# Graph attention on one core: additive masks shared out anew among three engines, and the opening slots rearranged

### What does this kernel compute?

```python
h = jnp.maximum(_layernorm(x, axis=-1), 0.0)
q = (h @ Wq + bq).reshape(b, n, H, HD)
k = (h @ Wk + bk).reshape(b, n, H, HD)
v = (h @ Wv + bv).reshape(b, n, H, HD)
scores = jnp.einsum('bqhd,bkhd->bhqk', q, k) / jnp.sqrt(jnp.float32(HD))
scores = scores + (1.0 - adj)[None, None, :, :] * -1000000000.0
attn = jax.nn.softmax(scores, axis=-1)
out = jnp.einsum('bhqk,bkhd->bqhd', attn, v).reshape(b, n, d)
return x + out @ Wo + bo
```

### Which lines change?

More masks leave the mask matmul: ScalarE writes those of unit 1 in seven of eight slots (four before) and of unit 3 in two (none before), and VectorE those of unit 0 in three slots, a slot ahead. In four slots the third mask is issued in front of the first exponential. `quad` takes its banks in the order 0, 2, 3, 1 and each waits only for its own last guest. In the opening slots the second batch's h is turned in slot -1 into `ps_attn` and `ps_job` and the third batch's in slot 5 into two banks, the first transposed maxima go to `ps_prob[1]`, the loads, projections, statistics and the bias product are put at other places, GpSimd takes the low part of Wv, and there are 68 warming transposes instead of 40, and ten more at three places.

```diff
     FIRST_JOBS = {-8: ("q0", 0), -7: ("k0", 0), -6: ("q1", 0), -5: ("k1", 0), -4: ("v0", 0), -3: ("v1", 0), -2: (None, 0),
-                  -1: ("q0", 1), 0: ("k0", 1), 1: ("v0", 1), 2: ("q1", 1), 3: ("k1", 1)}
-    BIAS_SLOT = 5
+                  -1: (None, 0), 0: ("q0", 1), 1: ("k0", 1), 2: ("q1", 1), 3: ("k1", 1), 5: ("v0", 1)}
+    BIAS_SLOT = -2
...
-    SCALAR_SECOND = (1, 4, 5, 6)
-    WARM_UP = 40
+    SCALAR_SOON = (1, 4, 5, 6)
+    SCALAR_FOURTH = (1, 5)
+    SCALAR_SECOND = (1, 2, 3, 4, 5, 6, 7)
+    VECTOR_FIRST = (2, 3, 7)
+    WARM_UP = 68
+    KEEP_WARM = 10
...
-            return (j == 3 or (j == 1 and s % SLOTS not in SCALAR_SECOND) or q < 2
+            return ((j == 1 and s % SLOTS not in SCALAR_SECOND) or (j == 3 and s % SLOTS not in SCALAR_FOURTH) or q < 2
                     or s >= SLOTS * B - MAX_AHEAD)
+        def by_vector(q):
+            return not by_matrix(q) and q % G == 0 and q // G % SLOTS in VECTOR_FIRST
...
-            if s in (-4, -3):
-                return [(1, s + 4)]
+            if s in (-1, 5):
+                return [(1 + (s > 0), d) for d in range(DT)]
...
         def h_bank(b, d):
-            return ps_max[1 + d] if b == 0 else ps_max[1]
+            if b == 1:
+                return (ps_attn, ps_job)[d]
+            return ps_max[1 if b > 2 else 1 + d]
+        def turned_bank(n):
+            return ps_prob[1] if n == 0 else ps_max[1]
...
-                return [None, [-8] * TT, [-1, -1, 0, 0], [1, 1, 2, 2]][b]
+                return [None, [-8] * TT, [2] * TT, [3, 3, 4, 4]][b]
...
-                return [None, [-6, -6, -5, -5], [1, 1, 2, 2]][b]
+                return [None, [-5, -5, -4, -4], [4] * TT][b]
...
+            sp.dma_start(x_in[1][:, :, :], x_tiles[1]).then_inc(x_loaded[1], 16)
+            load_weight("v", Wv)
             sp.dma_start(adj_raw[:, :, :], adj.rearrange("(t p) k -> p t k", p=P)).then_inc(loaded["adj"], 16)
-            load_weight("v", Wv)
...
-                for its, d in halves_h(s - 1):
-                    pe.wait_ge(h_taken[d], its + 1)
-                if group_maxima(s - 1) is not None:
-                    pe.wait_ge(max_rows_ready, group_maxima(s - 1) + 1)
-                for j in range(G):
+                for j in (0, 1, 2, 3) if s < 0 else (0, 2, 3, 1):
+                    for its, d in halves_h(s - 1):
+                        if h_bank(its, d) is ps_max[j]:
+                            pe.wait_ge(h_taken[d], its + 1)
+                    if j == 1 and group_maxima(s - 1):
+                        pe.wait_ge(max_rows_ready, group_maxima(s - 1) + 1)
...
+            def seed_first(s):
+                q = s * G
+                if not 0 <= q < GROUPS * TT * G or not by_vector(q):
+                    return
+                wait(dve, probs_ready, bank_user(q) + 1)
+                dve.tensor_scalar(bank_of(q)[:, :], maskT[:, q // G % TT, :].bitcast(fp32), MASK_SCALE, None,
+                                  ALU.mult).then_inc(seeded_first, 1)
...
                 low_h(s)
+                seed_first(s + 1)
                 layer_norm(s)
...
+                soon = s % SLOTS in SCALAR_SOON
+                if soon:
+                    seed(s, 2)
                 exponential(s, 0)
-                seed(s, 2)
+                if not soon:
+                    seed(s, 2)
+                seed(s, 3)
                 exponential(s, 1)
```

More of the change, by code:

```diff
@@ L162, in gnn_attention @@
         seeded = sem("seeded")
+        seeded_first = sem("seeded_first")
         scores_done = sem("scores_done")
@@ L224, in by_matrix @@
             s, j = divmod(q, G)
-            return (j == 3 or (j == 1 and s % SLOTS not in SCALAR_SECOND) or q < 2
+            return ((j == 1 and s % SLOTS not in SCALAR_SECOND) or (j == 3 and s % SLOTS not in SCALAR_FOURTH) or q < 2
                     or s >= SLOTS * B - MAX_AHEAD)
+        def by_vector(q):
+            return not by_matrix(q) and q % G == 0 and q // G % SLOTS in VECTOR_FIRST
         def seeds(q):
-            return sum(not by_matrix(i) for i in range(q + 1))
+            return sum(not by_matrix(i) and by_vector(i) == by_vector(q) for i in range(q + 1))
         def group_summed(s):
@@ L240, in halves_h @@
                 return [(0, d) for d in range(DT)]
-            if s in (-4, -3):
-                return [(1, s + 4)]
+            if s in (-1, 5):
+                return [(1 + (s > 0), d) for d in range(DT)]
             b, d = s // SLOTS + 2, s % SLOTS - H_AT
-            return [(b, d)] if 0 <= d < DT and has(b) and b > 1 else []
+            return [(b, d)] if 0 <= d < DT and has(b) and b > 2 else []
         def h_bank(b, d):
-            return ps_max[1 + d] if b == 0 else ps_max[1]
+            if b == 1:
[3 more added lines that the diff above has]
+            return ps_prob[1] if n == 0 else ps_max[1]
         def stats_slots(b):
             if b < 4:
-                return [None, [-8] * TT, [-1, -1, 0, 0], [1, 1, 2, 2]][b]
+                return [None, [-8] * TT, [2] * TT, [3, 3, 4, 4]][b]
             return [SLOTS * (b - 4) + i for i in (6, 7, 7, 8)]
@@ L341, in store @@
                 sp.dma_start(out_tiles[b][:, tiles, :], y[:, tiles, :]).then_inc(stored, 16)
-            load_x(1)
             load_x(2)
@@ L349, in _ @@
                 stack_up(2 * b + 1)
-                if has(b + 4):
+                if has(b + 4) and b > 0:
                     load_x(b + 4)
                 stack_maxima(2 * b + 1)
+                if b == 0:
+                    load_x(4)
                 if has(b + 1):
@@ L404, in _ @@
             pool.wait_ge(minus_ready, DT)
+            inverse_deviation(1)
             pool.wait_ge(loaded["bv"], 16)
@@ L425, in residual @@
                                    c_row[:, :].unsqueeze(1).to_broadcast([P, TT, D]), ALU.add).then_inc(res_ready, 1)
-            for b in (1, 2):
-                inverse_deviation(b)
+            pool.wait_ge(split_hi_ready, 3)
+            pool.tensor_tensor(w_lo["v"][:, :, :], w_raw["v"][:, :, :], w_hi["v"][:, :, :].bitcast(fp32),
+                               ALU.subtract).then_inc(weights_ready, 1)
             for n in range(GROUPS):
@@ L438, in _ @@
                         add(n, k, j)
+                    if n == 0 and k == 1:
+                        inverse_deviation(2)
             residual(B - 1)
@@ L445, in _, with keep_warm @@
                 pe.transpose(ps_job[:, :P], ident[:, :], ident[:, :])
+            def keep_warm():
+                for _ in range(KEEP_WARM):
+                    pe.transpose(ps_prob[0][:, :P], ident[:, :], ident[:, :])
             def quad(s):
@@ L491, in attend @@
                 if n == 0 and k == 0:
-                    pe.wait_ge(job_taken["q0"], 2)
+                    pe.wait_ge(h_taken[0], 2)
                 for j in range(G):
@@ L542, in unit @@
                         pe.wait_ge(minus_ready, DT)
+                    if q == 1:
+                        pe.wait_ge(max_rows_ready, 1)
                     pe.matmul(dst[:, :], mask_diag[:, :], maskT[:, k, :], start=True, stop=False)
                 else:
-                    wait(pe, seeded, seeds(q))
+                    wait(pe, seeded_first if by_vector(q) else seeded, seeds(q))
                 pe.matmul(dst[:, :], stacks[g][:KROWS, 1, j, k * P:(k + 1) * P], stacks[g][:KROWS, 0, j, :],
@@ L554, in turn_maxima @@
                 wait(pe, max_taken, (n + 1) * TT * G)
-                guest(s, 1)
-                pe.transpose(ps_max[1][:TT * G, :P], row_max[n % DT][:, :, :].rearrange("p j t -> p (j t)"),
+                if n == 0:
+                    pe.wait_ge(maskT_ready, TT)
+                else:
+                    guest(s, 1)
+                pe.transpose(turned_bank(n)[:TT * G, :P], row_max[n % DT][:, :, :].rearrange("p j t -> p (j t)"),
                              ident[:, :]).then_inc(max_turned, 1)
@@ L560, in turn_h @@
                 for b, d in halves_h(s):
-                    guest(s, 1)
-                    if b > 0:
+                    if b == 2:
+                        guest(s, 1 + d)
+                    elif b > 2:
+                        guest(s, 1)
                         wait(pe, h_taken[1 - d], b + d)
+                    elif b == 1:
+                        pe.wait_ge(job_taken["v1"], 1)
+                        pe.wait_ge(c_ready, 1)
                     wait(pe, normed_ready, (b + 1) * TT)
@@ L583, in job @@
                         wait(pe, job_taken[before], its + 1)
-                    if s == BIAS_SLOT + 1:
-                        pe.wait_ge(c_ready, 1)
                 hi, lo = hT_hi[b % 2], hT_lo[b % 2]
@@ L619, in value_bias @@
             def value_bias():
-                pe.wait_ge(job_taken["v1"], 2)
+                pe.wait_ge(job_taken["v0"], 1)
                 pe.wait_ge(bv_wide_ready, 1)
@@ L656, in _ @@
                 unit(s, 1)
-                turn_maxima(s)
                 turn_h(s)
                 job(s, 1)
+                turn_maxima(s)
```

(23 more changed lines are left out.)

### Where does the old version spend its time?

How to read it: one execution, slowest core, us unless ns; L and a number is a source line. 1 busy time by engine, 2 the same in 40 slices (tenths; PEclk the granted TensorE clock), 3 DMA queues, 4 the chain that set the end, 5 groups by cost and what they waited for, 6 DMA issues and landing times.

```text
span 691.9 us, 13077 instructions
## 1 busy us (share of the span) xinstructions
PE 660.6 (95%) x3772; PEld 370.8 (54%) x3772; DVE 525.7 (76%) x1449; ACT 555.9 (80%) x1049; POOL 554.4 (80%) x531
## 2 busy tenths in 40 slices
PE   7769999999999999999999999999999999999798
PEld 6445555555545555555555555555555555555254
DVE  4985887878788787878878787878888777777612
ACT  5348888989888898988888898888889888778752
POOL 4218888889988888898888889888888988687882
PEclk9978999999999999999999999999999999999999
DMA  6442244644425464452536455343545423344502
GB/s 220 123 92 78 73 130 107 169 108 114 117 77 148 99 170 109 130 126 88 126 86 168 109 136 127 96 119 88 159 109 139 107 86 90 89 123 108 137 18 77
DMA packets 61061, 79.11 MB, mean 114 GB/s; under 512 B 9152, under 2 KB 35904, under 8 KB 60992
## 3 DMA queue, kind: packets, MB, share of 16 engines
q1 hardware_dynamic: 60992, 78.29, 43.5%
HBM read 19.01 MB, written 8.39 MB: 40 GB/s over the span
## 4 chain that ended last, share of the span: by engine, by line
PE 65%; issue 13%; POOL 10%; ACT 5%; DVE 4%; DMA 2%; SPq 1%; POOLq 0%; ACTq 0%
PE ps_attn L496 14%; PE ps_prob L547 12%; PE ps_job L597 10%; POOL sums L419 7%; PE ps_max L472 6%; PE ps_prob L543 5%; PE ps_job L614 5%; PE ps_max L547 4%; PE ps_max L509 3%; PE ps_job L607 3%; DVE masked_out L688 2%; ACT ps_max L856 2%; ACT probsT L843 1%; PE ps_max L567 1%; DVE hT_lo L730 1%
## 5 line engine op out<-in xcount | busy, mean ns | idle before, releaser
L688 DVE CUSTOM_DVE_ANT_0 masked_out<-ps_max,mask 128x512 f32<-128x512 f32 x512 | 323.4, 683 | 30.4 <-PE ps_max L472 30.4
L419 POOL TENSOR_TENSOR sums<-sums,probsT 128x512 f32<-128x512 f32 x248 | 310.5, 1292 | 1.2 <-ACT probsT L843 1.0
L843 ACT ACTIVATE probsT<-ps_prob 128x512 f32<-128x512 f32 x384 | 227.6, 594 | 67.3 <-PE ps_prob L547 63.5
L419 POOL TENSOR_TENSOR sums<-probsT 128x512 f32<-128x512 f32 x128 | 160.8, 1288 | 78.7 <-ACT probsT L843 78.7
L547 PE MATMUL ps_prob<-stacks 98*128 98x512 f32 x384 | 167.5, 437 | 2.6 <-ACT ps_prob L856 2.3
L496 PE MATMUL ps_attn<-probsT,v_sb 128*32 128x512 f32 x1024 | 137.2, 608 | 0.5 <-ACT probsT L843 0.5
L547 PEld LDWEIGHTS ps_prob<-stacks 98*128 98x128 f32 x384 | 72.1, 188 | 112.4 <-ACT ps_prob L856 77.1
L856 ACT ACTIVATE ps_prob<-maskT 128x512 f32<-128x512 f32 x182 | 108.8, 598 | 1.9
L543 PE MATMUL ps_prob<-maskT,mask_diag 128*128 128x512 f32 x202 | 89.6, 444 | 0.0
L843 ACT ACTIVATE probsT<-ps_max 128x512 f32<-128x512 f32 x128 | 76.9, 601 | 11.2 <-PE ps_max L547 4.5
L472 PE MATMUL ps_max<-parts 32*128 32x512 f32 x512 | 67.6, 502 | 6.9 <-DVE hT_lo L730 3.7
(11 more groups left out here) (112 smaller groups left out, 897.8 us busy)
## 6 DMA issues: line engine op xcount, KB each, us to landing
stacks<-parts SPq DMA_DIRECT2D x384, 128.0 KB, 2.4
y<-in_x_dram SPq DMA_DIRECT2D x16, 512.0 KB, 3.8
out_dram<-y SPq DMA_DIRECT2D x32, 256.0 KB, 2.5
x_in<-in_x_dram SPq DMA_DIRECT2D x15, 512.0 KB, 3.6
adj_raw<-in_adj_dram SPq DMA_DIRECT2D x1, 1024.0 KB, 8.1
stacks<-max_rows SPq DMA_DIRECT2D x64, 8.0 KB, 1.8
x_in<-in_x_dram SPq DMA_DIRECT2D x4, 128.0 KB, 2.1
wq_raw<-in_L_gnn_Wq_dram SPq DMA_DIRECT2D x1, 256.0 KB, 2.9
```

The source lines that it names most:

```text
L419: pool.tensor_tensor(sums[g][:, j, :], first, probsT[k][:, j, :], ALU.add).then_inc(added, 1)
L688: dve.tensor_tensor_reduce(masked_out[i % 2][:, :], ps_max[j][:, :], mask[:, t, :], 1.0, -3e38, ALU.add, ALU.max, row_max[n % DT][:, j, t: ...
L843: act.activation(probsT[k][:, j, :], bank_of(q)[:, :], ACT.Exp).then_inc(probs_ready, 1)
```

### How fast was the old version?

| | before |
|---|---|
| time, median of 3 | 694.65 us (694.49 to 694.77) |
| profiled execution, its time | 693.64 us |
| its span | 691.9 us |
| PE busy | 660.6 us (95%) |
| ACT busy | 555.9 us (80%) |
| POOL busy | 554.4 us (80%) |
| DVE busy | 525.7 us (76%) |
| chain that ended last | PE 65%, issue 13%, POOL 10%, ACT 5%, DVE 4% |
| mask matmuls L543 into ps_prob | x202, 89.6 us |
| mask copies L856, ps_prob and ps_max | x182 and x122, 181.5 us |

### Did it help?

New time over old: 0.9704, so faster.

The changed kernel takes 673.46 us (median of 4, 672.31 to 674.46) against 694.57 us for the kernel before in the same comparison: ratio 0.9704, 95% interval 0.9676 to 0.9732. The time forecast was 674 us. That the sum came out does not yet say that its terms did.

The account below looks back on a forecast made before the run. The prediction took TensorE to set the pace in the steady stretch, with ScalarE waiting for it. From 694.65 us it took 13 us for the steady part and 7 us for the opening: about 674 us, 662 to 685 in 8 of 10 cases.

Parts of the forecast that it names:

- mask matmuls off TensorE: In a batch's eight slots, five mask matmuls of 0.23 us leave TensorE: some 18 us, about 13 us realised.
- the early third masks: In the steady slots, third masks moved earlier remove some waits for the ps_max mask; counted inside the 13 us.
- The opening: Before the first exponentials, moving both second-h halves takes about 4 us off the chain; 7 us net in all.
- The steady part: About 15.5 batches at 1.15 us of TensorE's stream each, some 18 us, of which about 13 us realised.
- The forecast's way to slower: Late masks from ScalarE and VectorE cost TensorE 0.3 us net in each of 128 slots: about 698 us; slower 0.05.

### Why the time was right and its largest term wrong

**The main cause.** The time fell because TensorE waits less behind the mask copy of a slot's third unit. ScalarE works in its program's order and wrote that mask behind the first exponential, although it stood idle in front of that exponential, for 0.56 us in one such slot of the kernel before. With the third mask moved in front of the first exponential as the only edit, the kernel took 676.64 us against 694.68, 18.0 us less where the whole change gave 21.1, and its batch 38.86 us instead of 40.03. Of these 1.17 us, 0.78 came in the three slots where TensorE's weight load had waited for the third mask, and 0.27 in a fourth, where a wait for the turned h of a later batch went with the same move. With that move undone, beside the masks' old writers, the changed kernel took 683.60 us instead of 672.97, and its batch 39.70 us instead of 38.64. So added last the move gives 10.6 us, about as much as the new opening and the new order of the banks give ahead of it (694.68 to 683.60 us); added first it gives 18.0. In the batch it gives 1.06 to 1.17 us either way. Why the two orders differ as much in time is not fully explained.

**The step that failed: mask matmuls off TensorE.** The prediction took five mask matmuls of 0.23 us out of TensorE's stream, 18 us in all, and counted 13 us as realised. Realised was none that can be measured: with the masks given back to their old writers the kernel took 672.97 us, with them moved 673.46 us. The prediction saw that ScalarE had idle time and that two slots would be crowded with eight of its mask copies and exponentials each, but treated that as a discount on the gain, and the whole gain went. In the kernel with the early third masks and the old writers TensorE is busy for 79.95 of 80 us and ScalarE for 73.5; the changed kernel takes 1.15 us a batch off TensorE, ScalarE goes to 74.4 and VectorE from 67.2 to 70.1 of 80 us, and TensorE's matmuls leave 1.5 us idle, where they left 0.05. The crowded slots are not all of it. One of them became longer, 5.43 us instead of 5.19, but the three slots in which VectorE now writes a mask and ScalarE another lost a mask matmul each too and stayed as long as they were. With VectorE's three masks of a batch given to ScalarE, the batch went from 38.83 to 39.33 us, though ScalarE would still have had time left on average: late masks cost in single slots. Which new wait costs how much was not separated. Nor was it run what mask matmuls off TensorE would give without the early third masks.

**The term that was too small: the early third masks.** The prediction named the waits for that mask and left them inside its 13 us without a price. They were in the trace of the kernel before, as a line of the waits: the weight load of the third unit waited 5.8 us in four batches. Times about 15 batches that is 22 us at most, and 18 us came. A line of 20.1 us stood above it, for the masks of the other banks. It stayed at 20.1 us in the run with that one edit, so none of the 18.0 us came from it; it belongs to weight loads that come behind matmuls still running. The line for the third mask overstates too: where it shows 0.45 us, TensorE's starts show 0.30 us lost.

**The opening: right direction, 7 us forecast, 3.9 us had.** Of the forecast 7 us, about 4 were read from the chain, for the two halves of the second batch's h that leave it; no row stood for the other 3. The first adds of probabilities start at 44.23 us instead of 52.10, but GpSimd's first addition to the residual only 3.9 us earlier, at 86.14 us instead of 90.07. The changed order puts GpSimd's inverse deviation of the third batch between its adds for the first group; it waits 4.07 us for statistics, and TensorE waits for the sums. With the statistics one slot earlier the time fell by a further 3.65 us to 669.81. The prediction followed VectorE's and ScalarE's work off the chain and did not ask what GpSimd would then be waiting for. It also counted the added warming transposes as a cost alone, while the granted clock from 16 to 64 us went from 0.70 to 0.98 up to 1.00. How much of the opening's gain is the clock's, and whether these transposes raised it, was not run.

**So the total was right by two errors that cancelled.** The steady part was forecast at 13 us for one reason and gave 16.8 us for another; the opening was forecast 3 us too high, and the end took 0.9 us more. The agreement 5 x 0.23 = 1.15 us with the measured 1.20 us a batch is a coincidence, and only the run with the masks given back to their old writers showed it. The forecast's way to slower does not add up either: 0.3 us more than the masks give back, in each of 128 slots, is 38.4 us, which even with the opening's 7 us taken off leads to 726 us and not to the 698 us that it names.

The Trainium skill, "Perfetto Trace Analysis", section "Identifying the Most-Contended Engine", says that matmul busy time is a poor measure of how near TensorE is to its limit, and that the floating-point rate reached and the busy share of weight loads are to be used instead. This trace agrees for the weight loads: from the kernel before to the one with the early third masks alone, matmul busy time from 240 to 400 us went from 158.53 to 159.69 us, under 1%, and weight loads from 88.33 to 91.89 us, 4.0%, while the batch became 2.9% shorter.

### What carries over to other kernels?

Before counting work taken off a busy engine as gain, find the waits of that engine that are real. For TensorE that is read from the distances between the starts of its matmuls, not from the wait of a weight load alone; and a wait is cheap to remove where its releaser had been idle shortly before. Moving one instruction ahead in ScalarE's queue, into idle time that the trace shows, gave more here than moving work between three engines. And when a sum fits, undo each part alone: two parts that change the same stretch can carry each other's name.

### What did the runs show of the hardware that was not expected?

A matmul that shares the stream with others costs what lies between starts: mask matmuls show a length of 0.39 to 0.42 us in the changed kernel, and seven more of them lengthened a batch by 1.40 us, 0.20 us each.

VectorE's copy of a mask from SBUF into PSUM took 676 ns on average, while one scaling of the same 128x512 fp32 shape inside SBUF took 426 ns in the same run. The Trainium skill, "VectorE: DVE Perf Modes", section "Why PSUM operands drop a tier", says that a PSUM operand keeps an fp32 instruction from the faster mode; the two durations agree with that. Here the operand in PSUM is the one written.
